# Finishing two batches of the first layer off VectorE, root and reciprocal for the last deviations, two shared blocks ahead of the second expert slots

## What was changed

1. Batches 2 and 3 of the first layer: the finishing of batch 3 goes from state batch 0 to state batch 1. Statistics stay on VectorE; variances, power, the root mean square factor and the shift go to GpSimd (`late_scales`), and the normalisation goes to ScalarE (`late_apply`, at state 13).
2. The last layer norm: instead of a power on GpSimd, ScalarE takes a square root (its table loaded ahead) and VectorE a reciprocal.
3. Blocks 0 and 1 of the shared block of batch 3 in the second layer run ahead of the second slots (`shared_pause`, and two silu and two copies on ScalarE); GpSimd multiplies them in slot steps 40 and 42 of its loop (`mult_pause`). Blocks 2 and 3 stay behind the slots. The slots' start on TensorE waits for ScalarE's two copies.

```diff
+        roots = area(12216, NT)
...
+        pause_up = (6, 0)
...
+            def shared_pause():
+                pe.wait_ge(*gate_set[1].at(HB))
+                for j in range(2):
+                    own = slice(NE * HID + j * P, NE * HID + (j + 1) * P)
+                    mm_(bank(4 + j), wg[:, own], nT_all[:, (NB - 1) * S:NB * S], start=True, stop=True)
+                    mm_(bank(pause_up[j]), wu[:, own], nT_all[:, (NB - 1) * S:NB * S], start=True, stop=True).then_inc(sh_ps[1].sem, 1)
...
                 pe.wait_ge(*expert_set[l].at(1))
                 pe.wait_ge(*counts_taken[l].at(1))
+                if l:
+                    shared_pause()
                 pe.wait_ge(*base_set[l].at(2 + l))
                 if l:
-                    pe.wait_ge(*gate_set[1].at(HB))
+                    pe.wait_ge(*gate_set[1].at(HB + 2))
...
-            shared_up(1, 3)
+            shared_up(1, 3, (2, 3))
...
                     act.wait_ge(*sT_set[1].at(3 * HB))
+                    for j in range(2):
+                        act.wait_ge(*sh_ps[1].at(HB + j + 1))
+                        A(own_T[3][:, j, :], bank(4 + j), ACT.Silu)
+                        cp(early_up[j], bank(pause_up[j])).then_inc(gate_set[1].sem, 1)
...
+            def late_apply(g):
+                act.wait_ge(late_pull, g - 1)
+                for t in range(g * QT, g * QT + QT):
+                    last = A(x_tile(t), x_tile(t), ACT.Identity, bias=pull[:, t:t + 1], scale=inv2[:, 0, t:t + 1])
+                last.then_inc(layer_out[0].sem, 1)
...
-                    if b == 0 and j in (1, 3):
-                        scale_fetched(2 + j // 3)
+                    if (b, j) in ((0, 1), (1, 2)):
+                        scale_fetched(b + 2)
+                    if b < 2 and j == 13:
+                        late_apply(b + 2)
...
-            shared_silu(1, 3)
+            shared_silu(1, 3, (2, 3))
+            act.preload_act_table(ACT.Sqrt)
             for b in range(NB):
-                last_norm(b)
+                act.wait_ge(*var_set[1].at(b + 1))
+                A(roots[:, b * QT:(b + 1) * QT], spread[:, 0, b * QT:(b + 1) * QT], ACT.Sqrt).then_inc(std_set[1].sem, 1)
+                if b:
+                    last_norm(b - 1)
+            last_norm(NB - 1)
...
                 for t in range(g * QT, g * QT + QT):
-                    steps.mark(V.bn_aggr(all_mv[:, t, :], all_stats[:, t, :]))
+                    last = V.bn_aggr(all_mv[:, t, :], all_stats[:, t, :])
+                last.then_inc(late_stats, 1)
...
                 v = all_mv[:, own, 1]
-                V.tensor_scalar(spread[:, 1, own], v, 1.0 + RMS_EPS, RMS_EPS * LN_EPS, ALU.mult, ALU.add)
+                if l == 0:
+                    V.tensor_scalar(spread[:, 1, own], v, 1.0 + RMS_EPS, RMS_EPS * LN_EPS, ALU.mult, ALU.add)
...
                     dve.wait_ge(*std_set[1].at(g + 1))
+                    link(V.reciprocal(inv2[:, 0, own], roots[:, own]))
...
-                        if b == 0 and j in (4, 6):
-                            g = 2 + j // 6
-                            dve.wait_ge(y_added, 2 * (g - 1))
-                            added_stats(g)
-                            variances(0, g)
-                        if b == 0 and j in (7, 9):
-                            norm_group(2 + j // 9)
+                        if (b, j) in ((0, 5), (1, 6)):
+                            dve.wait_ge(y_added, 2 * (b + 1))
+                            added_stats(b + 2)
...
+            def mult_pause(j):
+                pool.wait_ge(*gate_set[1].at(HB + j + 1))
+                own = own_T[3][:, j, :]
+                G.tensor_tensor(own, own, early_up[j], ALU.mult).then_inc(sT_set[1].sem, 1)
...
-                    if b == 0 and j in (1, 3):
-                        add_rows(2 + j // 3)
-                    if b == 0 and j in (4, 7):
-                        inverse_group(0, 2 + j // 7)
+                    if (b, j) in ((0, 2), (1, 3)):
+                        add_rows(b + 2)
+                    if (b, j) in ((0, 6), (1, 7)):
+                        late_scales(b + 2)
...
+            def late_scales(g):
+                own = slice(g * QT, (g + 1) * QT)
+                pool.wait_ge(late_stats, g - 1)
+                mean, v = all_mv[:, own, 0], all_mv[:, own, 1]
+                link(G.tensor_scalar(spread[:, 1, own], v, 1.0 + RMS_EPS, RMS_EPS * LN_EPS, ALU.mult, ALU.add))
+                link(G.tensor_scalar(spread[:, 0, own], v, LN_EPS, None, ALU.add))
+                link(G.tensor_tensor(inv2[:, :, own], spread[:, :, own], half[:, :, own], ALU.pow))
+                link(G.tensor_tensor(std_inv[:, own], spread[:, 0, own], inv2[:, 0, own], ALU.mult))
+                G.tensor_tensor(rms[:, own], std_inv[:, own], inv2[:, 1, own], ALU.mult).then_inc(rms_set, 1)
+                link(G.tensor_tensor(pull[:, own], mean, inv2[:, 0, own], ALU.mult))
+                G.tensor_scalar(pull[:, own], pull[:, own], -1.0, None, ALU.mult).then_inc(late_pull, 1)
...
+                    if l and i in (ROUTED + 1, ROUTED + 3):
+                        mult_pause((i - ROUTED) // 3)
...
-            shared_mult(3)
-            for g in range(NB):
-                inverse_group(1, g)
+            shared_mult(3, (2, 3))
```

More of the change, by code:

```diff
@@ L295, in build @@
         own_g_set = sem("own_g_set"); own_u_set = sem("own_u_set"); g_ps = sem("g_ps"); h_ps = layers("h_ps", ROUTED); th_set = layers("th_set", 0)
-        hs_set = layers("hs_set", ROUTED); hT_ps = layers("hT_ps", ROUTED)
-        hT_set = layers("hT_set", ROUTED); y_ps = layers("y_ps", ROUTED)
+        hs_set = layers("hs_set", ROUTED);
+        y_ps = layers("y_ps", ROUTED)
         yout_set = layers("yout_set", ROUTED)
@@ L306, in build @@
         weights_in = sem("weights_in"); y_added = sem("y_added"); y_scaled = sem("y_scaled"); gates_set = sem("gates_set")
-        fix_mid = sem("fix_mid")
-        var_set = layers("var_set", NB); first_inv = sem("first_inv")
-        std_set = layers("std_set", NB); layer_out = layers("layer_out", NB)
+        late_stats = sem("late_stats"); late_pull = sem("late_pull"); var_set = layers("var_set", 2); first_inv = sem("first_inv")
+        std_set = layers("std_set", 2); layer_out = layers("layer_out", NB)
         out_stored = sem("out_stored")
@@ L1786, in inverse_group, with shared_mult @@
                 G.tensor_tensor(inv2[:, some, own], spread[:, some, own], half[:, some, own], ALU.pow).then_inc(std_set[l].sem, 1)
-            def shared_mult(b):
-                for j in range(HB):
+            def mult_pause(j):
+                pool.wait_ge(*gate_set[1].at(HB + j + 1))
+                own = own_T[3][:, j, :]
+                G.tensor_tensor(own, own, early_up[j], ALU.mult).then_inc(sT_set[1].sem, 1)
+            def shared_mult(b, blocks=range(HB)):
+                for j in blocks:
                     pool.wait_ge(*gate_set[1].at((b - 2) * HB + j + 1))
```

## What the kernel has to compute

```python
# x: 4 sequences (batches) of 512 rows of 128 numbers, float32
x = layernorm(x + L0_attention(x))          # one head, softmax
x = layernorm(x + L0_ffn(x))                # 8 experts, two per row, and a shared block (silu)
x = layernorm(x + L1_state_space(x))        # rmsnorm, convolution, selective scan, gate
x = layernorm(x + L1_ffn(x))                # 8 gated experts, two per row, and a shared block

def layernorm(x):   return (x - mean(x)) / sqrt(var(x) + 1e-5)
def rmsnorm(x, w):  return x * rsqrt(mean(x * x) + 1e-6) * w
# selective scan, 256 channels, 16 states, along the 512 rows of a batch:
h = exp(delta * A) * h + (delta * u) * B;   y = sum over the states of h * C,  + u * D
# shared block of the second layer's FFN:
hs = silu(x @ ws_gate) * (x @ ws_up);  out = out + hs @ ws_down
```

## The kernel as it stood

| what | value |
|---|---|
| median of 3 runs | 682.43 us (680.45 to 683.62) |
| profiled execution: time, span | 681.31 us, 679.3 us |
| busy in the span: TensorE, VectorE, ScalarE, GpSimd | 80%, 65%, 51%, 55% |
| mean granted clock of TensorE | 0.937 |
| state-space stage, four batches | 224 to 478 us |
| TensorE idle ahead of the first transposition of the second slots | 4.24 us |
| VectorE, second combination of the second layer (line 1545, eight operations) | 2.30 us |

### Its profile

One profiled execution on the slowest core, in us unless ns is written; L12 is line 12 of the kernel. 1 busy time (PEld: TensorE's weight loads), 2 busy tenths in 40 slices (PEclk: granted clock), 3 DMA queues, 4 the chain that ended last, 5 costly groups with the idle time before them and its releaser, 6 DMA issues.

```text
span 679.3 us, 8893 instructions
## 1 busy us (share of the span) xinstructions
PE 540.5 (80%) x2936; PEld 375.0 (55%) x2936; DVE 439.9 (65%) x778; ACT 344.9 (51%) x617; POOL 376.2 (55%) x300
## 2 busy tenths in 40 slices
PE   6988886999956595679769968978696998889950
PEld 3666556999842232234224323433385898888930
DVE  2454672343244999999999999999784434343463
ACT  3534552444425865646975695776232444344432
POOL 1011126443077886976896698698415565655341
PEclk9999997999989698689999998989896998999995
DMA  3244002667113432343444345333001111111042
GB/s 109 59 162 165 22 12 60 210 209 202 33 47 108 158 125 93 104 147 134 145 145 154 128 145 177 125 124 110 5 13 35 38 44 33 40 38 37 21 125 62
DMA packets 36315, 66.25 MB, mean 98 GB/s; under 512 B 6401, under 2 KB 24390, under 8 KB 35632
## 3 DMA queue, kind: packets, MB, share of 16 engines
q1 hardware_dynamic: 30784, 44.57, 20.0%
q0 software_dynamic: 4768, 9.32, 5.5%
q10 hardware_dynamic: 720, 11.80, 4.8%
HBM read 57.60 MB, written 8.52 MB: 97 GB/s over the span
## 4 chain that ended last, share of the span: by engine, by line
PE 32%; DVE 30%; issue 13%; POOL 12%; ACT 5%; another core or an unknown queue 3%; DMA 2%; SPq 0%; POOLq 0%; DVEq 0%; ACTq 0%
DVE wide L1687 8%; PE ps L699 6%; PE ps L691 5%; PE ps L663 5%; DVE ps L1680 5%; PE ps L675 4%; POOL w L1836 4%; DVE w L1687 4%; PE ps L667 4%; POOL wide L1836 2%; PE ps L809 2%; ACT work L1179 2%; DVE work L1545 1%; DVE work L1429 1%
## 5 line engine op out<-in xcount | busy, mean ns | idle before, releaser
L1891 POOL DMA_INDIRECT rows<-xn_rows,source x78 | 75.4, 966 | 78.0 <-PE ps L685 24.8
L1687 DVE TENSOR_TENSOR_SCAN wide<-work,ps 128x1024 f32<-128x1024 f32 x43 | 98.2, 2283 | 1.1
L809 PE MATMUL ps<-wide,ident 128*128 128x512 f32 x128 | 68.3, 659 | 25.1 <-POOL wide L1836 25.1
L1680 DVE TENSOR_TENSOR ps<-ps,w 128x1024 f32<-128x1024 f32 x64 | 78.9, 1233 | 6.6
L809 PE MATMUL ps<-w,ident 128*128 128x512 f32 x124 | 67.4, 672 | 18.2 <-POOL w L1836 18.2
L1481 DVE TENSOR_TENSOR wide<-wide,ps 128x512 f32<-128x512 f32 x39 | 26.8, 687 | 67.6 <-PE ps L667 35.0
L1179 ACT ACTIVATE work<-work,a_neg 128x512 f32<-128x512 f32 x86 | 56.8, 711 | 25.8 <-DVE wide L1687 24.2
L1836 POOL TENSOR_TENSOR wide<-wide,w 128x1024 f32<-128x1024 f32 x22 | 51.7, 2353 | 21.4 <-DVE wide L1687 17.7
L809 PEld LDWEIGHTS ps<-wide,ident 128*128 128x128 f32 x128 | 24.2, 203 | 62.1 <-POOL wide L1836 40.3
L1836 POOL TENSOR_TENSOR w<-wide,w 128x1024 f32<-128x1024 f32 (+1 forms) x21 | 49.5, 2362 | 15.7 <-DVE wide L1687 15.5
L809 PEld LDWEIGHTS ps<-w,ident 128*128 128x128 f32 x124 | 24.4, 209 | 56.8 <-POOL w L1836 33.2
(11 more groups left out here) (286 smaller groups left out, 1153.2 us busy)
## 6 DMA issues: line engine op xcount, KB each, us to landing
w<-bc_rows SPq DMA_DIRECT2D x64, 512.0 KB, 3.7
w<-in_w ACTq DMA_DIRECT2D x2, 2304.0 KB, 9.8
wg<-in_wg ACTq DMA_DIRECT2D x1, 2304.0 KB
wu<-in_wu ACTq DMA_DIRECT2D x1, 2304.0 KB
wd<-in_wd ACTq DMA_DIRECT2D x1, 2304.0 KB
w<-y_choice SPq DMA_DIRECT2D x8, 256.0 KB, 3.7
y_slots<-yout SPq DMA_DIRECT2D x20, 64.0 KB, 1.5
rows<-xn_rows,source POOLq DMA_INDIRECT x78
```

The costliest lines, as they stand in the source:

```text
L809: last = mm_(bank(6 + h), ident[:, :], hc[j % 4][:, h, :], start=False, stop=(j == NS - 1))
L1680: V.tensor_tensor(dbu, du, bc_all[j % 4][:, 0:S].unsqueeze(1).to_broadcast([P, EH, S]), ALU.mult)\
L1687: V.tensor_tensor_scan(st[n % 3].rearrange("p h t -> p (h t)"), dA[n % 3].rearrange("p h t -> p (h t)"), dbu.rearrange("p h t -> p (h t)") ...
L1891: G.indirect_dma_start(out=xin[i % RING][:, :], out_offset=None, in_=xn_rows, in_offset=bass.IndirectOffsetOnAxis(ap=source[:, i:i + 1], a ...
```

## Measured

Run time went down by 1.8%.

The changed kernel takes 672.89 us (median, 669.13 to 680.05), the kernel before 683.97 us beside it; the ratio is 0.9818, 95% interval 0.9784 to 0.9851. One run of the changed kernel, 680.05 us, was in a slower state and is left out of the ratio. The profiled execution took 671.17 us, with a span of 669.4 us (679.3 before) and a mean granted clock of 0.938 (0.937).

A forecast was written before the change was run, and what follows sets the result against it. VectorE was taken to set the pace in state batch 0 (busy 67.41 of 69.69 us). Minus 8.8, plus 0.8, minus 1.0, plus 0.5, plus 0.5 gave minus 8.0: 674.4 us, between 670.5 and 678.5.

The forecast's parts named there:

- 8.8 us off VectorE in the first state batch: State batch 0: four-column products (5.1 us), normalisations (2.2) and variance operations (1.5) leave VectorE's path between scans, minus 8.8 us.
- GpSimd gives back 0.8 us, since about 55 us of its work fit under VectorE's pace in a batch: State batches 0 and 1: GpSimd, about 55 us busy in each, stays close under VectorE's pace; plus 0.8 us.
- its way to the other side: GpSimd falls behind in batches 0 and 1, scans wait; shared blocks at lower clock delay every slot; ends at 683 us.
- The power that the reciprocals replace was hidden already: End of the second layer: replacing GpSimd's hidden power saves nothing, while four reciprocals on VectorE cost plus 0.5 us.
- Minus 1.0 for the first combination: End of the second layer: without a GpSimd product beside it, the first combination falls from 3.32 us towards 2.30.
- Plus 0.5 for the slots' start: Ahead of the second slots: shared blocks fit TensorE's 4.24 us idling, but ScalarE's four copies may delay first slots, 0.5 us.
- the other fear of the forecast: Ahead of the second slots: the shared blocks run at the lower clock and delay every slot; part of ending at 683 us.

## Looking back

### Why the prediction was right, and where its sum was wrong

The forecast was 674.4 us, 8.0 us less than the 682.43 us of the kernel before: 8.8 us taken off VectorE, and small terms both ways. Measured were 672.89 us beside 683.97, 1.82% less by the ratio (1.49 to 2.16). Two things made the kernel faster. The finishing work of two batches left VectorE between its scans: alone, that made the kernel 0.72% faster (ratio 0.9928, 0.9892 to 0.9963). And GpSimd no longer has an operation at the end of the program, whose closing drain held the end up: alone, the square root and the reciprocal in place of GpSimd's power made it 0.55% faster (0.9945, 0.9919 to 0.997). Both without the third part gave 1.33% (0.9867, 0.982 to 0.9913). The first of the two was forecast, the second was not. That the total came out was in part luck: the gain in the states was put some 3.5 us too high, and 3.8 us at the end of the program were left out. With the measured terms (minus 8.8, plus 4.3, minus 1.0, plus 0.2, minus 3.8) the sum is about minus 9; the medians differ by 11.1 us, and no run says what the other 2 us are.

1. "8.8 us off VectorE in the first state batch": right. That batch fell from 69.69 to 59.84 us. Of the 9.85 us, 1.03 are the statistics of batch 3, which came back in the next batch, as the forecast said; 8.8 are gone. The forecast left out the variance operations of line 1565 (0.9 us), but its other rows overlap a little, and the two nearly cancel. What it did not see is why four columns cost so much. Each slow product of four columns ended with a GpSimd product of 128 x 1024 beside it, and the one that had none beside it took 0.16 us:

```profile
254.03 2.38 POOL L1836 TENSOR_TENSOR w<-wide,w 128x1024 f32<-128x1024 f32 x1 [2.37 <-DVE wide L1687]
255.20 1.23 DVE L1581 TENSOR_TENSOR work<-work 128x4 f32<-128x4 f32 x1
256.47 0.16 DVE L1582 TENSOR_TENSOR work<-work 128x4 f32<-128x4 f32 x1
...
263.87 2.36 POOL L1836 TENSOR_TENSOR wide<-w 128x1024 f32<-128x1024 f32 x1
264.76 1.49 DVE L1581 TENSOR_TENSOR work<-work 128x4 f32<-128x4 f32 x1
...
266.18 2.35 POOL L1814 TENSOR_TENSOR work<-work 128x1024 f32<-128x1024 f32 x1
266.28 2.27 DVE L1582 TENSOR_TENSOR work<-work 128x4 f32<-128x4 f32 x1
```

   So of the 5.1 us of these products some 4.5 were waiting for GpSimd, and not arithmetic.

   The Trainium skill, SBUF — State Buffer, section "Who interferes with whom", says that a VectorE instruction with two inputs in SBUF contends with a GpSimd instruction that reads SBUF, that a copy may, and that the later one waits for the whole of the other. By that rule a small operation beside a product of 2.35 us costs what is left of the product. The trace agrees: the three slow products above ended with GpSimd's, and a copy of four columns took 1.58 us beside a GpSimd product and ended with it, 0.17 where there was none.

2. "GpSimd gives back 0.8 us, since about 55 us of its work fit under VectorE's pace in a batch": the term that was mis-sized. The states as a whole became 4.55 us shorter (250.16 to 245.61), so about 4.3 of the 8.8 us were given back. 1.26 us went in the sixth state of the second batch (state 21), where the added sums shifted a GpSimd product onto VectorE's copy; with the sums cut to one column that cost vanished and the batch fell from 63.73 to 62.26 us. About 2 us (2.4 in these two executions) went at the gating of that batch, in the second state of the next one (state 33), which took 2.9 to 3.5 us extra in the five kernels with the whole of the work on GpSimd and 1.0 to 1.5 in the three without it. The seven small GpSimd operations, 3.3 us from first to last, stand right ahead of the four long products of the step sizes, and GpSimd's last product of the batch ends 4.69 us into the next batch instead of 2.75; TensorE's last additions wait for it, and VectorE for them. With the seven cut to three it ended at 2.75 again, and the extra time at that state fell from 3.4 to 1.6 us. The gating after that took 0.46 us more than before, but it varies as much between kernels that are alike in this work, so that is no shown cost. The forecast had compared GpSimd's busy time (55 us) with the length of the batch (60 us). It met the busy time well, but where in the batch the work stands decided. So its way to the other side, GpSimd falling behind and scans waiting, came true at two places, and not in every state.

3. "The power that the reciprocals replace was hidden already": wrong, and the step that was missing from the sum. The power itself was hidden: it ended at 670.18 us, while ScalarE normalised from 669.19 to 672.37 without a break. But GpSimd's closing drain ends only 8.9 us after its last operation: in the kernel before the last power ended at 670.2 us and the drain at 679.1, where SyncE, done at 675.1, had to wait for it. With the change the last GpSimd operation ends at 645.2 and the drain at 654.1. From the last variances to the end it was 10.37 us before and 6.60 now. Put back as one power of 1.04 us with an unused result, GpSimd's late operation brought back 10.37. The reciprocals cost 0.16 to 0.26 us of the combining, not 0.5.

   The Trainium skill, VectorE: DVE Perf Modes, section "The DRAIN you can't avoid", tells of drains of about 12 ns on all five engines, which come from the runtime ahead of a kernel and behind it. The drains here stand at line 91 of the kernel itself: SyncE's is as short (12 to 13 ns), but GpSimd's takes 10 us in all nine traces.

4. "Minus 1.0 for the first combination": right. It takes 2.31 us for 3.32 once the third part has moved two shared blocks, and with them the GpSimd product beside it, and the combining is 1.0 to 1.2 us shorter in all kernels with that part. "Plus 0.5 for the slots' start": the first transposition comes 4.28 us after the indices instead of 3.25, held by ScalarE's last copy, but the first group of eight products then takes 1.16 us instead of 1.92, at the upper level of the clock, and the second slot's transposition comes 6.85 us after the indices instead of 8.07. In three of the five profiled kernels with the third part the moved blocks ran partly at the lower level, the other fear of the forecast; the first transposition came at 5.98 us there, and the second at 8.55, half a microsecond late. In the length of the slots none of this shows: 127.5 to 133.4 us with the third part, 128.6 to 132.6 without. Alone the third part was worth nothing (0.9998, 0.9971 to 1.0024). Whether it is worth something beside the other two (1.82% with it, 1.33% without, the intervals overlap) is not settled.

5. Not in the forecast: a stretch of lower clock. In the profiled execution of the changed kernel TensorE ran most of its shared blocks ahead of the counts (the step that sorts the rows by expert) at the 1.2 GHz level, up to 2.06 us for a pair of products where the kernel before shows 1.02 to 1.11, with a granted clock of 0.69 (484 to 495 us) for 1.00 there (490 to 497 us), and the counts came 3.4 us later. All five kernels with the third part show this (26 to 28 us from the last state to the counts) and one of four without it (26.4; the others 21.6, 21.6 and 23.1), though TensorE reaches the third part only later. Why the clock falls there in some, no run shows.

### What to carry to other kernels

Look at the end of the program as at a stage of its own: read when each engine's closing drain ends, and let GpSimd do its last operation early. When work is moved to an engine that has time, read at which place of its queue it will stand and what waits behind it; a share of busy time below the other engine's pace does not say that it will be on time. And where a small VectorE operation takes many times its usual time beside GpSimd arithmetic, moving it wins more than its arithmetic, but any later shift of GpSimd's work can bring the same collision up elsewhere.

### What the runs showed of the hardware

- GpSimd's closing drain lasted until 8.9 us after its last operation, whether that was a power of 128 x 4 (670.18 to 679.06 and 668.52 to 677.37 us) or a product of 128 x 512 (645.24 to 654.11). VectorE's took 0.2 us, TensorE's 2.2 to 3.4, ScalarE's 2.0 to 2.9 including the wait for its last operations.
- VectorE's statistics (four of 128 x 128 in 0.86 us) kept their time beside a GpSimd product, while the copy of 128 x 4 behind them took 1.58 us instead of 0.17.
- The clock that TensorE was granted in one and the same stretch differed between kernels whose TensorE instructions there are the same: a pair of products in the second-layer blocks ahead of the counts took 1.02 us or 1.91.
